# DLRM tower on one core: two of four gathered groups per tile turned by VectorE blocks and HBM instead of TensorE

**Trace summary.** The page is one execution under the profiler, slowest core; times in us unless marked ns, Lnnn a source line. Parts: engine busy times, 40 slices in busy tenths (PEclk is TensorE's granted clock), DMA queues, the critical chain, the costliest instruction groups (busy, mean ns, idle before and its releaser), DMA issues.

```text
span 377.8 us, 14152 instructions
## 1 busy us (share of the span) xinstructions
PE 350.1 (93%) x6288; PEld 314.6 (83%) x6288; DVE 256.8 (68%) x732; ACT 133.8 (35%) x215; POOL 245.6 (65%) x260
## 2 busy tenths in 40 slices
PE   0786988999999999999999999999999999999987
PEld 0775887998799878997899888998889887998765
DVE  2999898922999069970999349980899429990220
ACT  2798122423124342313422234213432244313322
POOL 5777777777777777777777776776767666730000
PEclk9998999999999999999999999999999999999999
DMA  6974522232212322232222322223222311210000
GB/s 228 409 275 132 196 59 54 57 120 58 59 50 57 121 57 67 72 97 80 57 55 56 120 52 53 77 51 121 52 51 57 113 52 46 57 28 3 3 2 0
DMA packets 14013, 31.72 MB, mean 84 GB/s; under 512 B 5389, under 2 KB 6413, under 8 KB 13954
## 3 DMA queue, kind: packets, MB, share of 16 engines
q0 software_dynamic: 8192, 16.79, 16.8%
q1 hardware_dynamic: 5762, 14.04, 10.3%
HBM read 30.81 MB, written 0.01 MB: 82 GB/s over the span
## 4 chain that ended last, share of the span: by engine, by line
PE 81%; DVE 5%; ACT 5%; issue 4%; DMA 3%; SPq 1%; ACTq 0%
PE flip_ps L382 36%; PE gram_ps L404 13%; PE mlp_ps L430 11%; PE flip_ps L362 9%; PE mlp_ps L439 7%; DVE marks L582 5%; PE mlp_ps L432 4%; DMA feats<-small_rows 2%; ACT marks L696 2%; ACT hi L708 1%; PE pairs_ps L415 1%; ACT feats L629 1%; DMA emb<-tbl,idx 1%; PE mlp_ps L449 1%; DVE pair_dots L568 0%
## 5 line engine op out<-in xcount | busy, mean ns | idle before, releaser
L344 POOL DMA_INDIRECT emb<-tbl,idx x256 | 245.4, 958 | 88.4 <-issue 57.9
L582 DVE TENSOR_SCALAR marks<-id_cols,row_no 125x256 fp32r<-125x256 int16 x672 | 206.8, 384 | 1.9 <-PE flip_ps L382 1.9
L382 PE MATMUL flip_ps<-marks,hi 125*128 125x256 f32 x688 | 169.1, 287 | 13.6 <-DVE marks L582 13.5
L382 PE MATMUL flip_ps<-marks,lo 125*128 125x256 f32 x688 | 165.7, 283 | 0.4 <-issue 0.4
L382 PEld LDWEIGHTS flip_ps<-marks,hi 125*128 125x128 f32 x688 | 131.5, 191 | 17.4 <-issue 14.7
L382 PEld LDWEIGHTS flip_ps<-marks,lo 125*128 125x128 f32 x688 | 131.6, 191 | 0.0
L560 DVE STREAM_TRANSPOSE dots<-gram_ps 128x864 f32<-128x864 f32 (+1 forms) x32 | 25.3, 826 | 95.5 <-PE gram_ps L404 94.5
L629 ACT COPY feats<-flip_ps 128x512 f32<-128x512 f32 x40 | 33.2, 830 | 118.9 <-PE flip_ps L382 116.4
L404 PEld LDWEIGHTS gram_ps<-feats 128*27 128x27 f32 x4096 | 44.4, 104 | 23.8 <-issue 20.2
L546 ACT COPY feats<-flip_ps 128x512 f32<-128x512 f32 x64 | 45.0, 725 | 44.1 <-PE flip_ps L362 44.0
L404 PE MATMUL gram_ps<-feats 128*27 128x27 f32 x4096 | 53.5, 192 | 5.8 <-issue 5.2
(11 more groups left out here) (25 smaller groups left out, 65.9 us busy)
## 6 DMA issues: line engine op xcount, KB each, us to landing
emb<-tbl,idx POOLq DMA_INDIRECT x256
id_cols<-ids_in_pairs SPq DMA_DIRECT2D x6, 640.0 KB
feats<-small_rows SPq DMA_DIRECT2D x5, 512.0 KB, 7.2
id_cols<-ids_in_pairs SPq DMA_DIRECT2D x4, 256.0 KB, 6.0
dense_sb<-dense_columns SPq DMA_DIRECT2D x4, 256.0 KB, 8.9
w1p_sb<-w_pairs SPq DMA_DIRECT2D x1, 702.0 KB
hT<-small_rows SPq DMA_DIRECT2D x1, 640.0 KB, 13.0
w1p_sb<-small_rows SPq DMA_DIRECT2D x1, 640.0 KB, 14.2
```

Source lines behind the costliest of these rows:

```text
L344: nc.gpsimd.indirect_dma_start(emb[:, v, (f - 1) * P:f * P], None, tables[order[f - 1]][:, :], bass.IndirectOffsetOnAxis(ap=idx[:, t, orde ...
L382: last = nc.tensor.matmul(flip_ps[:, m % FLIP_BANKS, 2 * (s % 2):2 * (s % 2) + 2, :], part[s][0:R[s], half * x + c, :], marks[0:R[s], MARK ...
L582: last = nc.vector.tensor_scalar(marks[0:R[s], MARKS_AT[h] + c, :], id_cols[0:R[s], s, :], row_no[0:R[s], s, half * x + c:half * x + c + 1 ...
```

**Old kernel.**

| what | value |
|---|---|
| median of three runs | 380.93 us (380.86 to 381.18) |
| profiled execution, its own time | 379.74 us |
| its span | 377.8 us |
| granted TensorE clock, mean | 0.995 |
| PE (matmul) busy | 350.1 us, 93% |
| DVE (VectorE) busy | 256.8 us, 68% |
| POOL (GpSimd) busy | 245.6 us, 65% |
| ACT (ScalarE) busy | 133.8 us, 35% |
| chain that ended last: PE flip_ps L362 | 9% |
| chain that ended last: PE flip_ps L382 / DVE marks L582 | 36% / 5% |

**Computes.**

```python
# dense (2048,128) f32, ids (2048,26), 26 tables of (1000..125000, 128) f32
e = stack([tbl_f[ids[:, f]] for f in range(26)], axis=1)
combined = concatenate([dense[:, None, :], e], axis=1)          # (2048, 27, 128)
dots = einsum('bfd,bgd->bfg', combined, combined)
z = concatenate([dense, dots[:, triu_i, triu_j]], axis=1)       # 351 pairs
h = concatenate([z, dense], axis=1)
h = maximum(h @ W_top1 + b_top1, 0)                             # 607 -> 512
h = maximum(h @ W_top2 + b_top2, 0)                             # 512 -> 256
y = h @ W_top3                                                  # 256 -> 1
```

**Modification.** Of each tile from the third on, the first two of four gathered groups are no longer turned by TensorE. VectorE transposes them in 32x32 blocks into `staged`, the SP queue writes that to HBM and, when it is there, reads it back with four DMAs into `landed`, and ScalarE copies it to `feats`. The blocks of an odd tile stand on VectorE amid the marks of its own pair, those of an even tile behind the marks of the pair before; for tile 4 they stand behind `lay_out(2)`. The order of flips, layers and Gram pieces on TensorE moves with it, and so do the points that pace the gathers. The scratch space of the dynamic DMAs is cut to 4096.

```diff
+BY_HBM = 2
+STAGED = 2
+LANDED = 2 * BY_HBM
+        def by_hbm(t, k):
+            return t >= 2 and k < BY_HBM
+        def flips_of(t):
+            return [k for k in range(GROUPS) if not by_hbm(t, k)]
...
+            def move(t, k):
+                m = through(t, k)
+                v, w = m % STAGED, m % LANDED
+                sp.wait_ge(s_blocked, m + 1)
+                sp.dma_start(spilled[m, :, :, :], staged[:, v, :, :, :].rearrange("p b s f -> p b (s f)")
+                             ).then_inc(s_spilled[v], 16)
+                if m >= LANDED:
+                    sp.wait_ge(s_kept[t % 2], GROUPS * (t // 2 - 1) + k + 1)
+                sp.wait_ge(s_spilled[v], 16 * (m // STAGED + 1))
+                for b in range(QUADS):
+                    sp.dma_start(
+                        landed[QUAD * b:QUAD * (b + 1), w, :, :].rearrange("d (a s) f -> d a (s f)", a=QUADS),
+                        spilled[m, :, b, :].rearrange("(a d) r -> d a r", a=QUADS)).then_inc(s_landed[w], 16)
...
+            move(2, 0)
+            move(2, 1)
             for i in range(1, pairs):
-                if i >= 2:
-                    load_columns(i, slice(0, LOOKED_UP))
                 if i >= 2:
                     store(i - 2)
...
+                move(2 * i + 1, 0)
+                move(2 * i + 1, 1)
+                if i + 1 < pairs:
+                    load_columns(i + 1, slice(0, LOOKED_UP))
+                    move(2 * i + 2, 0)
+                    move(2 * i + 2, 1)
...
                     if t >= SLOTS:
-                        pool.wait_ge(s_flip, GROUPS * (t - SLOTS) + k + 1)
+                        if by_hbm(t - SLOTS, k):
+                            pool.wait_ge(s_blocked, through(t - SLOTS, k) + 1)
+                        else:
+                            pool.wait_ge(s_flip, flipped(t - SLOTS, k))
...
                 layer(i - 1, 0)
                 gram(2 * i, 0)
-                flip(odd, 0)
+                flip(odd, 2)
+                gram(2 * i, 1)
                 layer(i - 1, 1)
-                gram(2 * i, 1)
-                flip(odd, 1)
                 gram(2 * i, 2)
-                flip(odd, 2)
+                flip(odd, 3)
+                gram(2 * i, 3)
                 layer(i - 1, 2)
-                gram(2 * i, 3)
-                flip(odd, 3)
                 layer(i - 1, 3)
...
                 gram(2 * i + 1, 0)
-                next_flip(0)
+                next_flip(2)
+                gram(2 * i + 1, 1)
                 pair_rows(2 * i)
-                gram(2 * i + 1, 1)
-                next_flip(1)
                 layer(i - 1, H1C + 1)
                 gram(2 * i + 1, 2)
-                next_flip(2)
+                next_flip(3)
                 gram(2 * i + 1, 3)
-                next_flip(3)
                 third_layer(i - 1)
...
+            if by_hbm(t, k):
+                m = through(t, k)
+                engine.wait_ge(s_gram, PIECES * (t - 1))
+                engine.wait_ge(s_landed[m % LANDED], 16 * QUADS * (m // LANDED + 1))
+                copy(into, landed[:, m % LANDED, :, :]).then_inc(s_kept[u], 1)
+                return
...
+            def block(t, k):
+                m, e = through(t, k), t % SLOTS
+                dve.wait_ge(s_emb[e][k], 16 * GROUP * (t // SLOTS + 1))
+                if m >= STAGED:
+                    dve.wait_ge(s_spilled[m % STAGED], 16 * (m // STAGED))
+                nc.vector.transpose(
+                    staged[:, m % STAGED, :, :, :].rearrange("p b s f -> p f b s"),
+                    emb[:, e, GROUP * P * k:GROUP * P * (k + 1)].rearrange("p (f b d) -> p f b d", f=GROUP, b=QUADS)
+                    ).then_inc(s_blocked, 1)
...
+                if i == 1:
+                    block(2, 0)
+                    block(2, 1)
                 for h in range(AHEAD, HALVES):
                     mark(i, h)
                     if i == 1 and h == AHEAD + 3:
                         lay_out(1)
+                    if i >= 2 and h in (AHEAD + 2, AHEAD + 6):
+                        block(2 * i + 1, (h - AHEAD) // 4)
+                if i == 1:
+                    block(3, 0)
+                    block(3, 1)
+                if 2 <= i < pairs - 1:
+                    block(2 * i + 2, 0)
+                    block(2 * i + 2, 1)
                 lay_out(2 * i)
+                if i == 1:
+                    block(4, 0)
+                    block(4, 1)
                 if i + 1 < pairs:
                     for h in range(AHEAD):
                         mark(i + 1, h)
...
-                keep_all(2 * i + 1, range(0, 1))
+                keep_all(2 * i + 1, range(0, 3))
                 activate(i - 1, range(1, 2))
-                keep_all(2 * i + 1, range(1, 3))
-                activate(i - 1, range(2, 3))
                 keep_all(2 * i + 1, range(3, 4))
-                activate(i - 1, range(3, H1C + 1))
+                activate(i - 1, range(2, H1C + 1))
...
-    nc = bacc.Bacc("TRN2", target_bir_lowering=False, num_devices=1)
+    nc = bacc.Bacc("TRN2", target_bir_lowering=False, num_devices=1, dynamic_dma_scratch_size=4096)
```

More of the change, by code:

```diff
@@ L52, in tower @@
 def tower(nc, dense_columns, ids_by_sample, ids_in_pairs, row_numbers, tables, small_rows, eye, w1_pairs, w1, b1,
-          w2, b2, w3, out):
+          w2, b2, w3, spilled, out):
     fp32, fp32r, i32 = mybir.dt.float32, mybir.dt.float32r, mybir.dt.int32
@@ L100, in tower @@
         emb = sb("emb", [P, SLOTS, GATHERED * P])
+        staged = sb("staged", [P, STAGED, QUADS, QUAD, GROUP])
+        landed = sb("landed", [P, LANDED, P, GROUP])
         hi = [sb(f"hi_{s}", [P, N_CHUNKS[s], P], fp32r) for s in range(LOOKED_UP)]
@@ L153, in tower @@
         s_emb = [[sem(f"gathered_{v}_{k}") for k in range(GROUPS)] for v in range(SLOTS)]
+        s_blocked = sem("groups_transposed_in_blocks")
+        s_spilled = [sem(f"group_spilled_{v}") for v in range(STAGED)]
+        s_landed = [sem(f"group_landed_{w}") for w in range(LANDED)]
         s_dense = [sem(f"dense_loaded_{b}") for b in range(2)]
@@ L187, in looked_in, with through, flipped @@
             return range(2 * k, min(2 * k + 2, LOOKED_UP))
+        def by_hbm(t, k):
+            return t >= 2 and k < BY_HBM
+        def through(t, k):
+            return BY_HBM * (t - 2) + k
+        def flips_of(t):
+            return [k for k in range(GROUPS) if not by_hbm(t, k)]
+        def flipped(t, k):
+            return sum(len(flips_of(e)) for e in range(t)) + flips_of(t).index(k) + 1
         turns = []
@@ L195, in tower @@
             turns += [("look", i, k) for k in range(early)]
-            turns += [("flip", 2 * i, k) for k in range(GROUPS)] if i < EARLY else []
+            turns += [("flip", 2 * i, k) for k in flips_of(2 * i)] if i < EARLY else []
             turns += [("look", i, k) for k in range(early, LOOK_GROUPS)]
-            turns += [("flip", 2 * i + 1, k) for k in range(GROUPS)]
-            turns += [("flip", 2 * i + 2, k) for k in range(GROUPS)] if EARLY <= i + 1 < pairs else []
+            turns += [("flip", 2 * i + 1, k) for k in flips_of(2 * i + 1)]
+            turns += [("flip", 2 * i + 2, k) for k in flips_of(2 * i + 2)] if EARLY <= i + 1 < pairs else []
         turn_of = {what: m for m, what in enumerate(turns)}
@@ L211, in tower @@
         emptied_by |= {turn_flip(t, k): (s_kept[t % 2], GROUPS * (t // 2) + k + 1)
-                       for t in range(tiles) for k in range(GROUPS)}
+                       for t in range(tiles) for k in flips_of(t)}
         STEPS = H1C + H2C + 1
@@ L236, in flips @@
             def flips(t, k):
-                return [(s_flip, GROUPS * t + k + 1, 0.7)] if t % 2 or EARLY <= t // 2 < pairs else []
+                return [(s_flip, flipped(t, k), 0.7)] if t % 2 or EARLY <= t // 2 < pairs else []
             even, odd, following = 2 * i, 2 * i + 1, 2 * i + 2
-            places = [looks(h) for h in range(HALVES)] + part_of_layers(0)
[L241 to L246, removed]
+            if i == 0:
+                places = [looks(h) for h in range(HALVES)]
+                for k in range(GROUPS):
+                    places += [piece(even, k)] + flips(odd, k)
+                return places + [piece(odd, k) for k in range(PIECES)]
+            places = [looks(h) for h in range(HALVES)] + part_of_layers(0)
+            places += [piece(even, 0)] + flips(odd, 2) + [piece(even, 1)] + part_of_layers(1)
+            places += [piece(even, 2)] + flips(odd, 3) + [piece(even, 3)] + part_of_layers(2)
+            places += part_of_layers(3) + part_of_layers(H1C) + [piece(odd, 0)] + flips(following, 2)
+            places += [piece(odd, 1)] + part_of_layers(H1C + 1) + [piece(odd, 2)] + flips(following, 3)
+            return places + [piece(odd, 3)] + part_of_layers(H1C + H2C)
         reached = []
@@ L505, in _ @@
                 if i < EARLY:
-                    for k in range(GROUPS):
+                    for k in flips_of(2 * i):
                         flip(2 * i, k)
```

(22 more changed lines are left out.)

**Predicted.** Within a pair, VectorE's marks were taken to end the lookups and TensorE alone to pace the rest. Pair 2's lookups +5.5, its second half -1.5, pairs 3 to 7 -1: +3.0, about 384 us, range 377 to 389.

**Outcome.** Run time went up by 2.4%.

| | before | after |
|---|---|---|
| median, us (four runs each) | 381.06 (380.86 to 381.95) | 391.89 (389.21 to 394.26) |
| ratio to before | | 1.0239 (95%: 1.0186 to 1.0291) |
| profiled execution: time / span | 379.74 / 377.8 | 389.21 / 386.2 |

Slower by 2.4%; 384 us was predicted, with 377 to 389. The profiled execution of the changed kernel is the fastest of its four, so the traces account for 8.4 us of a difference of 10.8; what the other runs lost on top no trace shows. Ratios here leave out runs that the comparison counts as disturbed, medians are of all runs.

A forecast was written before the change was run, and what follows sets the result against it.

The forecast's parts named there:

- 28 flips removed, 13.7 us of TensorE's work: On TensorE: 112 of 256 transposes are removed; a flip of four advances it by 0.49 us, 28 x 0.49 = 13.7 us.
- The blocks amid the marks make the lookups 1.3 us longer a pair: VectorE, during a pair's lookups: two added block transposes, an estimated 0.63 us for 512 elements, cost +1.3 us a pair.
- Behind the lookups TensorE alone sets the pace, so three flips less give 1.5 us a pair: Between the end of the lookups and the last Gram piece: 7 flips become 4, about -1.5 us a pair.
- Tile 4's blocks wait for their gathers, and the 28 marks begin at 98.2: VectorE at tile 4: its block can't start before about 97.5, so 28 marks begin at about 98.2, before at 93.97.
- this passes to the end: Tile 4's delay passes through lay_out(3) to pair 2's marks: its lookups end about 5.5 us later, whatever pair 1 won.
- The sign of the forecast: Whole kernel: slower, by a sum of +3.0 us; chances slower 0.74, faster 0.2, within 0.2% 0.06.
- The trip through HBM arrives in time: Blocks written to HBM and read back: the trip should arrive in time; no cost was put into the sum.
- the last term: The saving behind the lookups, up to the last Gram piece: 7 flips become 4, about -1.5 us a pair.

**Why the prediction was wrong.**

It said slower, and it was; but by 3 us, and it was 10.8. Point by point:

- **28 flips removed, 13.7 us of TensorE's work.** Right: added up from each matmul's start to the next, the flips fell from 37.5 to 23.7 us.
- **The blocks amid the marks make the lookups 1.3 us longer a pair.** Right in the sum, for a reason that was half wrong: a block holds VectorE for 0.94 us, not 0.63, and about half a microsecond of slack took up the difference. In pairs 3 to 6 the lookups took 92.5 instead of 87.1 us, 1.34 a pair. With a quarter of each block the lookups were back at 87.2 us and the kernel at 1.0117 times before, against 1.0239 and 1.0226 for the change, each beside the kernel before on its own chip.
- **Behind the lookups TensorE alone sets the pace, so three flips less give 1.5 us a pair.** This is the step that failed. No other engine was in the way, but in that stretch, from a pair's first layer to the next pair's lay_out, TensorE did not run through: it stood still in mid-stream. The possible gain was even larger: in two pairs without standstills, with the change from tile 7 on, that stretch took 19.54 us against 21.64. In the changed kernel's pairs 3 to 6 it gave 1.8 us in all, where 6 were forecast, and 0.6 (86.0 against 86.6 us) in a repeat of the changed kernel. Four pairs at 19.54 would take 78.2 us; they took 84.8, and 5.7 of these 6.7 us are standstills. In this stretch of pairs 2 to 7 TensorE stood still for 7.8 us, against 2.0 before.
- **Tile 4's blocks wait for their gathers, and the 28 marks begin at 98.2.** Right to the tenth (98.25), by errors that cancel: the block began at 97.31, not 97.5, and held VectorE longer. lay_out of tile 3 was 4.1 us late. That this passes to the end is not borne out: with the waits for these gathers and for tile 3's trip taken away the start was 4.3 us earlier, but one pair later nothing was left, TensorE waited for GpSimd's next gathers, and the time stayed at 1.0222. The sign of the forecast hung on this step: without its 4.2 us the sum is 1.2 us faster than before. So that the direction came out right is in part luck.
- **The trip through HBM arrives in time.** Wrong for tile 3, whose blocks stand behind all marks of pair 1. ScalarE waits for it in order, and so does TensorE behind it (2.58 us). From the timeline of ScalarE:

```profile
87.19 0.74 ACT L598 COPY feats<-landed 128x512 f32<-128x512 f32 x1 [4.24 <-DMA landed<-spilled]
92.34 0.74 ACT L598 COPY feats<-landed 128x512 f32<-128x512 f32 x1 [4.41 <-DMA landed<-spilled]
```

Two later waits of ScalarE for the trip, of 2.67 and 1.39 us, held up nothing on TensorE.

The main cause, outright: VectorE's blocks stand in the stretch whose end VectorE sets, and the flips' saving, which should have paid for them, came in by less than half. In the two profiled executions the lookups of pairs 2 to 7 grew by 8.3 us (six times 1.3, or 7.8, were forecast), and shrank back when the blocks did; the start was 4.1 us late (4.2 forecast); the stretch behind the lookups gave back 4.1 us, where six times 1.5, or 9.0, were forecast. That is 8.4 us in the span instead of 3, and nearly all of the difference is the last term. That this term is lost inside TensorE's own matmul runs is shown by the run with start, trip and blocks all reduced (the start's waits taken away, 1/32 of the trip's bytes, 32 instead of 512 elements a partition in each block): the lookups were as short as before, the flips as few as after, and the kernel was still no faster (380.5 to 388.7 us beside 381.0 to 383.6), with the Gram matmuls spread over 64.4 instead of 55.6 us. A part of that spread are pauses of 0.1 to 0.3 us, whose cause stays open.

Where TensorE stands still, the traces show. Each standstill of over 0.7 us in a run of like matmuls of both kernels ends 1.2 to 1.6 us after the end of one packet of the queue that carries instructions, and no two of those packets start less than 3.2 us apart. And counted along the instructions that a trace records of TensorE (matmuls, weight loads and semaphore waits), all 99 standstills of over 0.4 us behind the first 48 us, in the traces of both kernels and of all nine further runs, come at the same place of every 256, give or take one. The changed kernel has 12,497 such instructions and 48 packets, some 260 to a packet. So TensorE stands still where the instructions of one packet end and those of the next are not there yet. The DMA view of the changed kernel in a window about the beginning of the standstill that ended at 315.37 (312.4 to 314.2 us; packets, MB, share of 16 engines):

```profile
q1 hardware_dynamic: 223, 0.28, 43.6%
q0 software_dynamic: 37, 0.09, 19.6%
q8 instruction: 1, 0.02, 5.3%
```

One instruction packet travels there amid a spill and gathers, and TensorE goes on 1.3 us after its end. The Trainium skill (Runtime: NRT & Kernel Launch, section Instruction fetch mechanics) says that an engine's instructions are streamed in blocks of 16 KiB, 256 instructions, by a DMA queue of its own, and that the cost of a block's boundary is mostly hidden. The trace agrees on the size (0.79 MB in 48 packets) and on the 256; hidden it was for the most part before the change (2.3 us of standstills from 100 us to the end), and no longer after it (9.7).

Why the next packet comes too late is shown in part. With the traffic alone in the old order these standstills were 3.5 us and the time 0.9989 times before; with start, trip and blocks all reduced in the new order they were 7.7 us. So the new order brings most of them. The bytes add some: with the start's waits removed they were 9.4 us, and 6.4 when the trip's bytes were cut to 1/32 as well, but the time was no shorter for it (1.0222 and 1.0239). What it is in the order is argued, not shown: a Gram piece is 64 matmuls and 64 weight loads in some 0.7 us, and the new order runs the pieces two by two with a single flip between them, 264 instructions in some 2 us, where the old one had a flip behind each piece; no run changed this order alone. The runs spread over 5 us, more than before, and what the slower ones lost was not seen.

**What to carry to other kernels.**

Before moving work to an engine with idle time, ask in which stretch it will stand: VectorE was busy 68% of the span, but it set the end of the lookups, and what was put there beyond half a microsecond of slack was paid. A wait that is won at one place is worth only as much as the next limit leaves: gathers that run without a pause, or the stream of instructions in a dense stretch. So read what the best pair does and what the worst one does before multiplying a saving by the number of pairs.

**What the runs showed of the hardware.**

- A block transpose from SBUF to SBUF with its output at every fourth element took 1.108 us for 512 elements a partition, 0.405 for 128 and 0.223 for 32: 1.83 ns an element from 128 to 512. The lay_out transposes from PSUM took 1.080 for 864 and 0.573 for 416, 1.13 ns an element. Whether the stride of the output makes the difference was not tried. The Trainium skill (Vector Engine (DVE) Microarchitecture Reference, section The reshape front-end and per-opcode configuration) says that a transpose sustains one element per cycle and lane; the rate per element was not one and the same here.
- TensorE's standstills of over 0.4 us, 99 in eleven traces, came at one place of every 256 of its instructions, and those of both kernels in a run of like matmuls, over 0.7 us, ended 1.2 to 1.6 us after the end of an instruction packet.
- After TensorE had stood still for 2.58 us until 94.05 and for 1.93 us until 107.75, the granted clock was at half for a stretch each, 1.2 instead of 2.4 GHz; before the change it was full there. The windows view after (columns as above):

```profile
95.40:98.80 3.40, 3.40 (x9) 2.72 (x9) 1.49 (x4) 0.47 (x1) 2.49 (x4) 0.50 0.51 134
98.80:109.10 10.30, 8.16 (x295) 6.31 (x294) 10.25 (x29) 1.64 (x4) 7.86 (x9) 1.00 0.37 108
109.10:112.50 3.40, 3.40 (x18) 3.40 (x17) 2.62 (x8) 0.00 (x0) 2.49 (x4) 0.50 0.22 55
```

In the last of these stretches TensorE started 18 matmuls, where the kernel before started 32 in the same 3.4 us at full clock.
